# Expert rows loaded further ahead, ranks by two products, output copies on two engines, and another place for the causal products

**Profiler page.** One profiled execution on the slowest core, in us unless ns is written; L12 is line 12 of the kernel. 1 busy time (PEld: TensorE's weight loads), 2 busy tenths in 40 slices (PEclk: granted clock), 3 DMA queues, 4 the chain that ended last, 5 costly groups with the idle time before them and its releaser, 6 DMA issues. The chain is left out here.

```text
span 3101.5 us, 44784 instructions
## 1 busy us (share of the span) xinstructions
PE 2551.6 (82%) x14446; PEld 1772.0 (57%) x14446; DVE 1923.9 (62%) x3628; ACT 1355.5 (44%) x1946; POOL 589.9 (19%) x630
## 2 busy tenths in 40 slices
PE   4999999999992368888888888888888888873765
PEld 3788888888882245455455545554555444423664
DVE  3888888888882145666666666566656666512433
ACT  1444444444440123655455555555555555441221
POOL 0212111121210000121212121212122122211344
PEclk9999999999996666999988888898889977656777
DMA  2121211112112333432333223322332223104332
GB/s 72 35 72 41 71 41 50 61 37 71 41 65 69 99 92 89 113 92 68 97 102 112 73 69 102 119 74 62 102 119 75 72 65 86 35 18 134 118 116 69
DMA packets 158732, 240.03 MB, mean 77 GB/s; under 512 B 21080, under 2 KB 116905, under 8 KB 150064
## 3 DMA queue, kind: packets, MB, share of 16 engines
q1 hardware_dynamic: 153136, 226.23, 24.1%
q0 software_dynamic: 5504, 12.63, 1.1%
HBM read 145.38 MB, written 94.95 MB: 77 GB/s over the span
## 5 line engine op out<-in xcount | busy, mean ns | idle before, releaser
L1479 DVE TENSOR_REDUCE c_row_max<-b_psum 128x2 f32<-128x1024 f32 x512 | 624.7, 1220 | 479.6 <-PE b_psum L1200 477.1
L1335 ACT ACTIVATE c_prob<-b_psum 128x1024 f32<-128x1024 f32 x512 | 526.4, 1028 | 490.0 <-PE b_psum L1218 486.9
L1218 PE MATMUL b_psum<-c_cq,c_ck 25*128 25x512 f32 x1024 | 281.3, 544 | 130.4 <-ACT c_prob L1335 126.5
L1228 PE MATMUL b_psum<-c_prob,c_v_aug 128*32 128x512 f32 x2048 | 325.2, 713 | 0.1
L1200 PE MATMUL b_psum<-c_bk,c_bq 24*128 24x512 f32 x1024 | 282.8, 548 | 42.5 <-DVE c_row_max L1479 30.8
L1218 PEld LDWEIGHTS b_psum<-c_cq,c_ck 25*128 25x128 f32 x1024 | 104.3, 199 | 335.3 <-ACT c_prob L1335 245.5
L315 PE MATMUL a_psum<-a_yT_hi,a_w_hi 128*128 128x512 f32 x512 | 205.8, 402 | 7.1 <-issue 4.7
L315 PE MATMUL a_psum<-a_yT_lo,a_w_hi 128*128 128x512 f32 x512 | 202.5, 396 | 0.0
L315 PE MATMUL a_psum<-a_yT_hi,a_w_lo 128*128 128x512 f32 x512 | 202.5, 396 | 0.0
L1086 PE MATMUL b_psum<-c_g_hi,b_f_hi 128*128 128x512 f32 x256 | 123.8, 484 | 70.3 <-DMA c_g_lo<-g_scratch 65.1
L464 DVE TENSOR_TENSOR_SCAN a_st_sb<-a_decay,a_kv_sb 128x512 f32<-128x512 f32 x128 | 156.8, 1225 | 4.4
(11 more groups left out here) (297 smaller groups left out, 5706.8 us busy)
## 6 DMA issues: line engine op xcount, KB each, us to landing
g_scratch<-a_g_hi SPq DMA_DIRECT2D x16, 1024.0 KB, 4.0
g_scratch<-a_g_lo SPq DMA_DIRECT2D x16, 1024.0 KB, 6.9
c_g_hi<-g_scratch SPq DMA_DIRECT2D x16, 1024.0 KB, 6.7
c_g_lo<-g_scratch SPq DMA_DIRECT2D x16, 1024.0 KB, 8.8
stack_scratch<-c_qk_hi SPq DMA_DIRECT2D x256, 64.0 KB, 1.6
d_wt<-expert_scratch SPq DMA_DIRECT2D x19, 834.0 KB, 4.4
c_bq<-stack_scratch SPq DMA_DIRECT2D x128, 96.0 KB
c_bk<-stack_scratch SPq DMA_DIRECT2D x128, 96.0 KB
```

Of the source, the lines that this page charges most:

```text
L1218: mm = nc.tensor.matmul(psum[:, SCORE + x, :], ck[r, j, cut(kb)], cq[r, j, :], start=True, stop=True)
L1228: mm = nc.tensor.matmul(psum[32 * g:32 * g + 32, PV, :], v_aug[:, kb, HPG * j + g, :], prob[:, (2 * i + g // 2) % 4, g % 2, :], start=(kb ...
L1335: nc.scalar.activation(prob[:, i % 4, :, :], psum[:, SCORE:SCORE + 2, :], ACT.Exp, scale=DH1 ** -0.5).then_inc(S["exp"], 1)
L1479: nc.vector.tensor_reduce(row_max[:, t, at:at + 3:2], psum[:, MAX:MAX + 2, :], AX.X, ALU.max).then_inc(S["row_max"], 1)
```

**Old kernel.**

- time, median of 3 runs: 3084.74 us (3076.33 to 3098.54)
- profiled execution: 3103.34 us, span 3101.5 us, granted TensorE clock 0.866
- busy over the span: PE 82%, PEld 57%, DVE 62%, ACT 44%, POOL 19%
- 1300 to 2700 us, attention (1400 us): PE 1205.21, DVE 891.19, ACT 758.56 us busy; clock 0.87
- 2900 to 2950 us, experts (50 us): PE 34.74, DVE 21.55, POOL 18.41 us busy; clock 0.77, DMA share 0.40

**Task.**

```python
# gated linear attention: per chunk
A = jnp.einsum('bhtd,bhsd->bhts', qg, kg) * causal
o_intra = jnp.einsum('bhts,bhse->bhte', A, vi)
...
rms = jnp.sqrt(jnp.mean(o * o, axis=-1, keepdims=True) + EPS)
o_n = o / rms * g_norm_w
o = o_n * g * jax.nn.sigmoid(g)
...
# softmax attention, router, experts
x = _layer_norm(src + attn, ln1_g, ln1_b)
keys = (x @ router_w + router_b)[..., 0]
expert_idx = jnp.remainder(jnp.floor(keys).astype(jnp.int32), N_EXPERTS)
for e in range(N_EXPERTS):
    h = jax.nn.relu(x @ W1[e] + b1[e])
    y = h @ W2[e] + b2[e]
    ff_out = ff_out + jnp.where((expert_idx == e)[..., None], y, 0.0)
return _layer_norm(x + ff_out, ln2_g, ln2_b)
```

**Modification.** In `experts` the loads are put in another order: the rows of group k+1 are asked for right behind the expert weights of group k, with five row buffers instead of four and four weight buffers instead of three. In `rank`, VectorE forms the running count over the four tiles of a sequence by one scan with a carry mask, a subtraction and a copy (`ahead`), and TensorE makes two products instead of eight; `mask` and `spot` are laid out expert first. The copy of the attention output `O` to SBUF goes from ScalarE to VectorE, behind ScalarE's square. The causal products `A` 2 and 3 come one step earlier, ahead of `xT`, which comes one step later, with `xTlo`. The items of the router are moved by up to one step.

```diff
--- before.py
+++ after.py
@@ -744,16 +744,17 @@
     put(13, "C2", "xr")
     put(20, "C2", "keys", 0)
     put(21, "C2", "keys", 1)
-    put(22, "C2", "keys", 2)
-    put(24, "C2", "rank")
-    put(25, "C2", "slot")
-    put(26, "C2", "scatter")
+    put(21, "C2", "keys", 2)
+    put(21, "C2", "ahead")
+    put(25, "C2", "rank")
+    put(26, "C2", "slot")
+    put(27, "C2", "scatter")
     put(9, "C2", "r1_ld")
     put(14, "A0", "front2")
     put(14, "A1", "A", 0)
-    put(15, "A0", "xT")
-    put(16, "A0", "xTlo")
-    put(16, "A1", "A", 2)
+    put(15, "A1", "A", 2)
+    put(16, "A0", "xT")
+    put(17, "A0", "xTlo")
     put(16, "A0", "xnb_st")
     put(17, "B", "mT", 0)
     put(18, "A0", "mqk")
@@ -901,8 +902,11 @@
         pool_carrier = sb("pool_carrier", [P, TILES])
         keys = sb("keys", [P, 8, TILES])
         keys_i = sb("keys_i", [P, 2, TILES], I32)
-        mask = sb("mask", [P, TILES, EXPERTS])
-        spot = sb("spot", [P, TILES, EXPERTS])
+        mask = sb("mask", [P, EXPERTS, TILES])
+        spot = sb("spot", [P, EXPERTS, TILES])
+        upto_here = sb("upto_here", [P, EXPERTS, TILES])
+        ahead = sb("ahead", [P, (TILES + 1) * EXPERTS])
+        carry = sb("carry", [P, EXPERTS, TILES])
         slot = sb("slot", [P, TILES])
         slot_i = sb("slot_i", [P, TILES], I32)
 
...
@@ -1179,17 +1183,13 @@
                                                       start=(k == 0), stop=(k == 1))
                         mm.then_inc(filled, 1)
                     elif kind == "rank":
-                        pe.wait_ge(S["mask"], upto(stage, 1, 1))
+                        pe.wait_ge(S["ahead"], upto(stage, 3, 3))
                         take("rank")
-                        out, m, one = bank("rank"), mask[:, :, :].rearrange("p t e -> p (t e)"), EXPERTS
-                        nc.tensor.matmul(out[:, 0:TILES * one], causal[:, :], m, start=True, stop=False, skip_group_check=True)
-                        for d in range(1, TILES):
-                            nc.tensor.matmul(out[:, d * one:TILES * one], ones_row[:, :], m[:, 0:(TILES - d) * one], start=False,
-                                             stop=(d == TILES - 1), skip_group_check=True)
-                        for t in range(TILES):
-                            mm = nc.tensor.matmul(out[:, TILES * one:(TILES + 1) * one], ones_row[:, :], m[:, t * one:(t + 1) * one],
-                                                  start=False, stop=(t == TILES - 1), skip_group_check=True)
-                        mm.then_inc(filled, 1)
+                        out = bank("rank")
+                        nc.tensor.matmul(out[:, 0:(TILES + 1) * EXPERTS], ones_row[:, :], ahead[:, :], start=True, stop=False,
+                                         skip_group_check=True)
+                        nc.tensor.matmul(out[:, 0:TILES * EXPERTS], causal[:, :], mask[:, :, :].rearrange("p e t -> p (e t)"), start=False,
+                                         stop=True, skip_group_check=True).then_inc(filled, 1)
                     elif kind == "max":
                         if i % STEPS == 0:
                             pe.wait_ge(S[f"b_in{i // STEPS}"], upto(stage, 128, 128))
@@ -1316,8 +1316,7 @@
                         turn_on(f"O{i}")
                         act.wait_ge(S["o_n"], upto(stage, 1, 0))
                         o = bank(f"O{i}").rearrange("p (t d) -> p t d", t=2)
-                        nc.scalar.copy(o_sb[:, 2 * i:2 * i + 2, :], o)
-                        nc.scalar.activation(o_n[:, 2 * i:2 * i + 2, :], o, ACT.Square).then_inc(S["o_ready"], 1)
+                        nc.scalar.activation(o_n[:, 2 * i:2 * i + 2, :], o, ACT.Square).then_inc(S["o_square"], 1)
                     elif kind == "oT":
                         turn_on(f"oT{i}")
                         nc.scalar.copy(o_f[:, i, :], bank(f"oT{i}")).then_inc(S["o_f"], 1)
@@ -1358,6 +1357,9 @@
                 nc.vector.memset(own_rows[32 * h:32 * h + 32, h:h + 1], 1.0).then_inc(S["set"], 1)
             nc.vector.memset(v_aug[:, :, :, DH1:DH1 + 1], 1.0).then_inc(S["set"], 1)
             nc.vector.memset(step[:, :], float(SEQ)).then_inc(S["set"], 1)
+            nc.vector.memset(carry[:, :, :], 1.0).then_inc(S["set"], 1)
+            dve.wait_ge(S["set"], 9)
+            nc.vector.memset(carry[:, :, 0:1], 0.0).then_inc(S["set"], 1)
             nc.vector.tensor_scalar(number, token0[:, :], -float(SEQ), None, ALU.add).then_inc(S["set"], 1)
 
             def rounds(base, add, now):
@@ -1455,6 +1457,10 @@
                             nc.vector.tensor_tensor(a_sb[:, h, :].rearrange("p (t d) -> p t d", t=TILES),
                                                     bank(f"A{h}").rearrange("p (t d) -> p t d", t=TILES),
                                                     causal[:, :].unsqueeze(1).to_broadcast([P, TILES, P]), ALU.mult).then_inc(S["a_ready"], 1)
+                    elif kind == "ocopy":
+                        dve.wait_ge(S["o_square"], upto(stage, 2, i + 1))
+                        nc.vector.tensor_copy(o_sb[:, 2 * i:2 * i + 2, :],
+                                              bank(f"O{i}").rearrange("p (t d) -> p t d", t=2)).then_inc(S["o_ready"], 1)
                     elif kind == "O2":
                         dve.wait_ge(S["o_ready"], upto(stage, 2, 2))
                         nc.vector.tensor_reduce(o_ms[:, 0, :], o_n[:, :, :].rearrange("p t (h d) -> p (t h) d", d=GDV), AX.X,
@@ -1524,19 +1530,27 @@
                             nc.vector.scalar_tensor_tensor(out=keys[:, 1, :], in0=keys[:, 0, :], scalar=-4.0, in1=keys[:, 4, :],
                                                            op0=ALU.mult, op1=ALU.add).then_inc(S["keys"], 1)
                             dve.wait_ge(S["keys"], upto(stage, 12, 12))
-                            nc.vector.tensor_tensor(mask[:, :, :], keys[:, 1, :].unsqueeze(2).to_broadcast([P, TILES, EXPERTS]),
-                                                    expert_id[:, :].unsqueeze(1).to_broadcast([P, TILES, EXPERTS]),
+                            nc.vector.tensor_tensor(mask[:, :, :], keys[:, 1, :].unsqueeze(1).to_broadcast([P, EXPERTS, TILES]),
+                                                    expert_id[:, :].unsqueeze(2).to_broadcast([P, EXPERTS, TILES]),
                                                     ALU.is_equal).then_inc(S["mask"], 1)
+                    elif kind == "ahead":
+                        dve.wait_ge(S["mask"], upto(stage, 1, 1))
+                        nc.vector.tensor_tensor_scan(upto_here[:, :, :].rearrange("p e t -> p (e t)"), carry[:, :, :].rearrange("p e t -> p (e t)"),
+                                                     mask[:, :, :].rearrange("p e t -> p (e t)"), 0.0, ALU.mult, ALU.add).then_inc(S["ahead"], 1)
+                        dve.wait_ge(S["ahead"], upto(stage, 3, 1))
+                        nc.vector.tensor_tensor(ahead[:, 0:EXPERTS * TILES].rearrange("p (e t) -> p e t", e=EXPERTS), upto_here[:, :, :],
+                                                mask[:, :, :], ALU.subtract).then_inc(S["ahead"], 1)
+                        nc.vector.tensor_copy(ahead[:, EXPERTS * TILES:], upto_here[:, :, TILES - 1]).then_inc(S["ahead"], 1)
                     elif kind == "slot":
                         turn_on("rank")
                         r = bank("rank")
-                        nc.vector.tensor_tensor(spot[:, :, :], r[:, 0:TILES * EXPERTS].rearrange("p (t e) -> p t e", t=TILES),
-                                                place[:, :].unsqueeze(1).to_broadcast([P, TILES, EXPERTS]), ALU.add).then_inc(S["spot"], 1)
+                        nc.vector.tensor_tensor(spot[:, :, :], r[:, 0:TILES * EXPERTS].rearrange("p (e t) -> p e t", e=EXPERTS),
+                                                place[:, :].unsqueeze(2).to_broadcast([P, EXPERTS, TILES]), ALU.add).then_inc(S["spot"], 1)
                         dve.wait_ge(S["spot"], upto(stage, 2, 1))
                         nc.vector.tensor_tensor(place[:, :], place[:, :], r[:, TILES * EXPERTS:(TILES + 1) * EXPERTS], ALU.add).then_inc(S["place"], 1)
                         nc.vector.tensor_tensor(spot[:, :, :], spot[:, :, :], mask[:, :, :], ALU.mult).then_inc(S["spot"], 1)
                         dve.wait_ge(S["spot"], upto(stage, 2, 2))
-                        nc.vector.tensor_reduce(slot[:, :], spot[:, :, :], AX.X, ALU.add).then_inc(S["slot"], 1)
+                        nc.vector.tensor_reduce(slot[:, :], spot[:, :, :].rearrange("p e t -> p t e"), AX.X, ALU.add).then_inc(S["slot"], 1)
                         dve.wait_ge(S["slot"], upto(stage, 2, 1))
                         nc.vector.tensor_copy(slot_i[:, :], slot[:, :]).then_inc(S["slot"], 1)
 
@@ -1544,7 +1558,7 @@
 
         @block.gpsimd
         def _(pool):
-            pool.wait_ge(S["set"], 9)
+            pool.wait_ge(S["set"], 11)
 
             def rounds(base, add, now):
                 def upto(stage, per, k):
@@ -1664,7 +1678,7 @@
         def cut(t):
```

(28 more changed lines are left out.)

**After the run.** Run time went down by 4.2%.

The kernel now takes 2959.28 us (median of 10 runs, 2946.94 to 2979.1), against 3094.88 us for the kernel before (median of 10 runs): a ratio of 0.9582, interval 0.9548 to 0.9616, or some 130 us less.

A forecast was written before the change was run, and what follows sets the result against it. TensorE's work was taken to bound both the experts' groups (9.7 us) and the attention rounds (about 100 us). 3085 - 62 (experts) - 50 (attention, 3.4 us a round over 15 rounds) = 2973 us, range 2935 to 3010.

The forecast's parts named there:

- The experts: Experts' stage: with rows and weights asked for earlier the load leaves the chain, 4 us for each of 16 periods, about 62 us net.
- the floor: Experts' stage: a group costs TensorE's own work, 5.8 + 2.8 + 1.1 = 9.7 us, and no less, down from 13.73 us.
- near behind: Experts' stage: GpSimd's scatter is close behind TensorE's 9.7 us a group, so no shorter group was expected.
- The start of the stage: Start of the experts: the first weights now come behind the first rows, 2 us lost.
- The ranks: Attention rounds: six of eight rank products go, 0.46 us each, 2.8 us a round of TensorE's own time.
- The causal products: Attention: no 2 us wait for the transposes' low half, but a wait for their own earlier banks; about 1 us gained.
- The output copies: Attention: ScalarE spared two copies of 0.6 us, perhaps half counts; VectorE's added work delays row maxima, about 1 us back.
- The other terms: Attention, besides the ranks: causal products about 1 us gained, half of ScalarE's two 0.6 us copies, about 1 us back on VectorE.

**Why the prediction was right.**

The direction and the time held: 2973 us were forecast with a range of 2935 to 3010 us, 2959.28 us were measured. The gain was some 130 us where 112 were summed up. The main cause is the order of the expert loads, which alone brought the ratio to 0.9746 (78 us of 3060), and next the six rank products less, which alone brought it to 0.9818 (56 us, and 41 to 70 us by its interval); the two together gave 0.9524, beside 0.9579 for the whole change.

1. **The experts, forecast 62 us, measured 84 us in the profiles.** The mechanism was right: before, the row load stood in one queue behind a weight load that waited for a W2 product, so W2 product, row load and transposes followed each other, 13.7 us for a group. With only the order of the loads changed, and the old number of buffers, the stage took 200.0 us, against 285.8 us in the profile before and 280.5 to 281.3 us in three kernels with the old order on the same chip. The Trainium skill says in "DMA: Bandwidth & Descriptors", in the section on the anatomy of one DMA, that a wait for a semaphore happens on the issuing sequencer, before dispatch. The trace agrees, here for the queue of SyncE: in the period from 2937 to 2951 us before, the weight load was issued at 2943.4 us, as the W2 product ended, and the row load behind it at 2944.5 us.

   The step that failed is the floor. The prediction added up TensorE's work as 5.8 + 2.8 + 1.1 = 9.7 us a group and took that for the new period. But 5.8 us for the W2 product and 1.1 us for the transposes were durations behind a wait for the rows of about 4 us (59.5 us in 15 waits), most of them at half pace: the granted clock was 0.50 from 2936.1 to 2941.0 us, over the transposes and most of the W2 product, and 0.74 in the 2.2 us behind that. With the rows there in time the granted clock in the stage went from 0.75 to 0.99, the W2 product took 3.5 us and the transposes 0.4 us. The Trainium skill, "TensorE: Matmul & The Clock Gate", section "HAM oscillation — how this bites in real kernels", describes this pattern, a wait for a DMA in every tile and each next tile begun at half clock; the trace agrees, with 0.50 behind the wait for the rows and 1.00 over the same work once that wait was gone. So TensorE's sum fell to 3.5 + 2.8 + 0.4 = 6.7 us a group, and GpSimd's chain, which the prediction saw "near behind", became the limit: root 1.05 us, VectorE's last step, four scatters of 0.98 us with 0.30 us between them, 8.4 us from root to root. That limit could be read from the trace before: GpSimd sat idle for 5.2 us in a period of 13.7 us, and the rest of that period was 8.5 us. 13.7 - 8.4 = 5.3 us over 16 periods is 85 us, close to the 84 us of the profiles; with the order alone the gain was 78 us by the ratio.

2. **The start of the stage, forecast 2 us lost.** The first W1 product came 6.8 us after the padding rows of the sorted table had landed before (2830.1 to 2836.9 us) and 7.5 us after it now (2761.3 to 2768.8 us): 0.7 us lost.

3. **The ranks, forecast 2.8 us a round.** This term was right: from the first record of the ranks to TensorE's next item were 3.43 us before and 0.55 us after, 2.9 us less a round, or some 45 us over the 16 sequences. With this part alone the time fell by 56 us by the ratio (41 to 70 us) and by 50 us between the medians, so the removed time explains the gain within its interval; whether some 10 us more came with the clock or with the router's items, moved by a step, is not shown. The eight products had run at half pace (clock 0.50 from the first to the last of them in the round that was looked at, behind waits of 1.3 and 0.9 us), and the two that are left run mostly at full pace, 0.27 us each in place of 0.43 us.

4. **The causal products, forecast 1 us a round gained.** Nothing: alone 1.0015 (0.9985 to 1.0046). One wait of 1.3 us a round went, the wait of 2.0 us changed only its name, and the granted clock did not rise. The prediction had left the products a wait of about 1 us for their own earlier banks; it was 2.0 us. A belief formed on the traces after the result, that the two waits close together cost another 3 us a round by the clock, fell with the same run.

5. **The output copies, forecast about as much gained on ScalarE as lost on VectorE.** Nothing gained: alone the ratio was 1.0104 (1.0053 to 1.0154). TensorE's wait for exponentials shrank by 0.6 us a round and its wait for row maxima grew by 0.9 us. Most of the 1% goes with a lower granted clock, whose cause is open. In the whole change the causal products and the copies together are worth nothing, and more likely cost a little: 2953.76 us with them and 2942.56 us without, 33 of 36 pairs of runs that way, though the intervals of the two ratios overlap.

So the attention came out at about the 50 us forecast, but by the ranks alone. The other terms, 0.6 us a round together, did not come, and that the total shows no lack of them is luck. The 68 us of the two profiles is no measure of it, because the profiled execution of the kernel before had long rounds: eight in a row of 102.3 to 102.5 us, while the same attention code in the run with only the loads reordered had rounds of 95.6 to 102.3 us.

**What to carry to other kernels.**

When a load stands in one queue behind another that waits for a consumer, ask for it in the order in which it is needed before adding buffers: here the order alone did it all (200.0 us for the stage with the old buffers, 201.4 us with more). Before a sum of durations is taken for the floor of a stage, see at which granted clock they were taken: what ran behind a wait may run at half pace, and when the wait goes the next engine's chain, not the old sum, sets the period. That next limit can be read beforehand: for each engine, the period less the idle time that goes with the wait. When times are added up by groups of instructions, look whether neighbours overlap: here the group sums gave 4.17 us where the start times gave 3.43. Products with 4, 8, 12 and 16 columns took 354, 361, 368 and 383 ns a record here, at half pace, so fewer of them was worth more than narrower ones; moving a copy to another engine that is waited for as well was worth nothing.

**What the runs showed of the hardware that was not expected.**

The same instructions gave rounds of different length within one execution, and the granted clock went with it. In the run with only the loads reordered, whose attention is that of the kernel before, the windows of three rounds:

```profile
1684.70:1780.30 95.60, 81.76 (x557) 48.34 (x557) 64.38 (x115) 55.21 (x76) 21.05 (x20) 0.95 0.33 96
...
1973.70:2072.90 99.20, 85.27 (x554) 50.09 (x555) 64.36 (x114) 55.16 (x77) 21.06 (x20) 0.91 0.32 92
2072.90:2175.20 102.30, 88.23 (x554) 51.57 (x554) 64.36 (x113) 55.21 (x77) 21.05 (x20) 0.88 0.30 89
```

VectorE, ScalarE and GpSimd are busy equally long in all three; TensorE 81.8, 85.3 and 88.2 us. A difference of 6.7 us a round, over twice the 2.9 us that the ranks free on TensorE, thus comes with the clock and without any change of the code, and a length may repeat (eight rounds of 102.3 to 102.5 us before, nine of 95.5 or 95.6 us after). In such a kernel two single profiles do not measure a change of a few microseconds a round.
